# Cross attentions of a four-block transformer kernel: per-head products of value and output matrices, with a direct projection of the attention outputs

**Profile.** How to read it: one execution, slowest core, us unless ns; L and a number is a source line. 1 busy time by engine, 2 the same in 40 slices (tenths; PEclk the granted TensorE clock), 3 DMA queues, 4 the chain that set the end, 5 groups by cost and what they waited for, 6 DMA issues and landing times.

```text
span 753.9 us, 11894 instructions
## 1 busy us (share of the span) xinstructions
PE 678.4 (90%) x4388; PEld 424.5 (56%) x4388; DVE 474.1 (63%) x1096; ACT 421.6 (56%) x641; POOL 318.5 (42%) x223
## 2 busy tenths in 40 slices
PE   2868799999999999879999899999999998878894
PEld 1555445555555554547996565555555543546794
DVE  7787966665766641578874765757665602556775
ACT  3632274555555555226663877778677775232781
POOL 3221561210222000204563769878888884002372
PEclk9977666999999999989999989999999999996898
DMA  9500200000000000303531011201220011000520
GB/s 250 126 1 2 67 1 0 2 14 13 15 2 14 14 14 13 116 24 107 172 72 42 1 46 46 58 14 45 59 58 28 12 38 37 33 1 16 181 72 12
DMA packets 26091, 34.65 MB, mean 46 GB/s; under 512 B 9218, under 2 KB 15922, under 8 KB 26034
## 3 DMA queue, kind: packets, MB, share of 16 engines
q1 hardware_dynamic: 26034, 33.90, 15.6%
HBM read 33.39 MB, written 0.34 MB: 45 GB/s over the span
## 4 chain that ended last, share of the span: by engine, by line
PE 72%; DVE 16%; ACT 6%; issue 3%; POOL 2%; DMA 1%; SPq 0%; DVEq 0%; ACTq 0%; POOLq 0%
PE PS L1897 18%; PE PS L1876 15%; PE PS L1844 9%; PE PS L2044 7%; PE PS L2057 5%; DVE mx L1299 3%; PE PS L1613 3%; PE PS L1605 3%; PE PS L1587 2%; ACT PS L971 1%; PE PS L1912 1%; PE PS L1683 1%; PE PS L1804 1%; ACT P L951 1%; PE PS L1783 1%
## 5 line engine op out<-in xcount | busy, mean ns | idle before, releaser
L1299 DVE TENSOR_REDUCE mx<-PS 128x1 f32<-128x500 f32 (+2 forms) x352 | 209.7, 646 | 104.5 <-PE PS L1844 104.0
L951 ACT ACTIVATE P<-PS 125x896 f32<-125x896 f32 x192 | 168.9, 917 | 117.1 <-PE PS L1876 112.0
L1844 PE MATMUL PS<-Kh,Qh 64*128 64x500 f32 (+1 forms) x448 | 127.5, 382 | 3.9 <-DVE Ql L1283 1.6
L1844 PEld LDWEIGHTS PS<-Kh,Qh 64*128 64x128 f32 x448 | 71.7, 195 | 68.0 <-DVE mx L1299 35.3
L1876 PE MATMUL PS<-Ql,Kh 64*125 64x448 f32 x384 | 99.6, 409 | 1.8 <-ACT PS L971 1.7
L1876 PE MATMUL PS<-Qh,Kh 64*125 64x448 f32 x384 | 88.6, 370 | 0.0
L752 POOL TENSOR_TENSOR wl<-we,wh 128x1024 fp32r<-128x1024 f32 (+1 forms) x16 | 30.2, 1894 | 132.9 <-DVE wh L1396 132.9
L701 POOL TENSOR_TENSOR Kl<-Y,Kh 128x750 fp32r<-128x750 f32 x16 | 29.1, 1827 | 127.4 <-ACT Y L930 112.7
L1897 PE MATMUL PS<-P,craw 125*64 125x448 f32 x384 | 82.8, 552 | 0.0
L1897 PE MATMUL PS<-P,XX 125*64 125x448 f32 x384 | 82.5, 551 | 0.0
L1876 PE MATMUL PS<-Qh,Kl 64*125 64x448 f32 x384 | 79.7, 373 | 0.4 <-DMA Qh<-negT 0.4
(11 more groups left out here) (256 smaller groups left out, 1152.9 us busy)
## 6 DMA issues: line engine op xcount, KB each, us to landing
we<-in_W SPq DMA_DIRECT2D x16, 256.0 KB, 2.8
li2x<-maxima SPq DMA_DIRECT2D x8, 437.5 KB
rden<-inverses SPq DMA_DIRECT2D x28, 112.0 KB, 2.8
Y<-in_ctxT SPq DMA_DIRECT2D x8, 375.0 KB, 6.0
we<-in_gp SPq DMA_DIRECT2D x8, 256.0 KB, 2.6
we<-in_up SPq DMA_DIRECT2D x8, 256.0 KB, 3.1
we<-in_dp SPq DMA_DIRECT2D x8, 256.0 KB, 3.1
craw<-in_ctx SPq DMA_DIRECT2D x1, 2016.0 KB
```

Of the source, the lines that this page charges most:

```text
L951: sc.activation(P[:, n % 2, h2, :, :], PS[0:KP, 2 * h2:2 * h2 + 2, 0:HALF], ACT.Exp, scale=scale) \
L1299: v.tensor_reduce(dst, src, AX.X, ALU.max).then_inc(max_read[t], 1)
L1844: ins = pe.matmul(PS[:, max_bank(b, m, t), k * n:(k + 1) * n], q[:, r * 128:(r + 1) * 128], Kh[64 * t:64 * t + 64, b % 3, o:o + n], start= ...
```

**Timings so far.**

| what | value |
|---|---|
| median of 3 runs | 754.1 us |
| profiled execution: own time / span of the trace | 755.63 / 753.9 us |
| TensorE busy | 678.4 us (90%) |
| VectorE / ScalarE / GpSimd busy | 474.1 / 421.6 / 318.5 us |
| chain that ended last, share of TensorE | 72% |
| granted TensorE clock, mean | 0.934 |
| first cross: last weighing matmul ends; sums spread by `L1974` | 297.57; 298.17 to 299.19 us |
| first cross: the four adds of `L1181` start at | 305.25, 306.20, 307.07, 307.94 us |
| second cross: last weighing matmul starts in a group from 628.56 for 1.72 us; sums spread by `L1978` | 633.33 to 634.32 us |
| before the first cross: three warming matmuls of `L1587`; `hat` (`L1143`) | 84.97 to 89.82 us; 88.36 to 89.48 us |
| before the second cross: six warming matmuls of `L1587`; `hat` (`L1143`) | 403.17 to 407.68 us; 406.32 to 407.68 us |

**Task.**

```python
v = jnp.einsum('btc,hcd->bhtd', yn, wv)                 # first: H=16, D=32
a = softmax(q @ k.T * D ** -0.5)
o = jnp.einsum('bhst,bhtd->bhsd', a, v)
o = o.transpose(0, 2, 1, 3).reshape(..., H * D)
x_out = x + o @ li1_w + li1_b
...
vh = (kv @ Wv).reshape(B, M, 16, 64)                    # second: D=64
out = einsum('bhnm,bhmd->bhnd', softmax(...), vh)
return out.transpose(0, 2, 1, 3).reshape(B, N, 1024) @ Wo + bo
```

**Change tried.** Ahead of each cross attention, 16 matmuls form for every head the product of its value matrix and its 32 or 64 rows of the output matrix, a 64x128 matrix; ScalarE moves them into `wvo`, two heads (h, h + 8) on 128 partitions. The per-head value products after the attention, their moves and the projection in chunks go; instead 8 matmuls per token tile, over 128 partitions each, take `outs` (laid out by tile) to the output. Tile 0 is projected before the last sums are spread, tiles 1 and 2 after that and beside the last inversion, tile 3 after the last division. For the first cross attention the value matrix is transposed on the chip (4 matmuls in place of one), for the second it comes transposed from DRAM. The warming matmuls ahead of the queries go from (3, 6) to (1, 3), those within `outputs` (3, 1) go.

```diff
-            WARM_QUERIES = (3, 6)
+            WARM_QUERIES = (1, 3)
-            WARM_OUTPUTS = (3, 1)
...
+            def transpose_values():
+                for c in range(4):
+                    ins = pe.matmul(PS[:, 2, c * CTX:(c + 1) * CTX], wv_raw[:, c * 128:(c + 1) * 128], fold[:, :],
+                                    start=True, stop=True)
+                ins.then_inc(valuesT_ps, 1)
+
+            def fold_outputs(call, wo):
+                groups = len(WVO_BANKS[call])
+                D = 128 // groups
+                for h in range(HEADS):
+                    h2, hh = divmod(h, PAIRS)
+                    r, c = h % groups, h // groups
+                    ins = pe.matmul(PS[64 * h2:64 * h2 + 64, WVO_BANKS[call][r], hh // groups * C:(hh // groups + 1) * C],
+                                    valuesT[call][D * r:D * r + D, c, :], wo(c)[D * r:D * r + D, :], start=True, stop=True)
+                ins.then_inc(wvo_ps, 1)
+
+            def project_outputs(call, t):
+                pe.wait_ge(o_out, BATCH * call + 2 * t + 2)
+                for hh in range(PAIRS):
+                    ins = pe.matmul(PS[0:TP, 3 + (t + 1) % TILES, 0:C], outs[:, t, 0, hh, :], wvo[:, hh, :],
+                                    start=hh == 0, stop=hh == PAIRS - 1)
+                ins.then_inc(proj_ps, 1)
...
                     weigh(2 * n)
                     weigh(2 * n + 1)
+                pe.wait_ge(wvo_moved, call + 1)
+                pe.wait_ge(negT_ready, BATCH * (call + 1))
+                project_outputs(call, 0)
                 if call == 1:
                     denominators(KPAIRS * BATCH // 2 - 1)
...
                 mm.then_inc(denb_ps, 1)
+                for t in range(1, TILES):
+                    project_outputs(call, t)
-            def outputs(call):
-                ...
...
+            transpose_values()
             key_transposes(0, 0)
...
+            pe.wait_ge(projections_read, 1)
+            fold_outputs(0, lambda c: w_a2[0][:, c * C:(c + 1) * C])
             pe.wait_ge(y_ready, 4)
             to_fm(hat, WARM_QUERIES[0])
             queries(0, wq2, 3 * 16)
             cross(0)
-            outputs(0)
-            project(lambda c, t: tok(big1[:, c, :], t), lambda c: w_a2[0][:, c * C:(c + 1) * C], 4)
             mlp(w_a2, WARM_MLP[1])
...
+            fold_outputs(1, lambda c: w_oL1[:, c, :])
             to_fm(hat, WARM_QUERIES[1])
...
             cross(1)
-            outputs(1)
-            project(lambda c, t: tok(big1[:, c, :], t), lambda c: w_oL1[:, c, :], 8)
```

More of the change, by code:

```diff
@@ L161, in build_program @@
         wkd = sb("wkd", [128, 8, 128])
-        wvd = sb("wvd", [128, HEADS * 64])
+        wvo = sb("wvo", [128, PAIRS, C])
         wk_raw = sb("wk_raw", [128, 4, CTX])
@@ L165, in build_program @@
         lny_g = sb("lny_g", [128, CTX])
-        fold = sb("fold", [CTX, 2, CTX])
+        fold = sb("fold", [CTX, CTX])
         attn_w = sb("attn_w", [128, C])
@@ L236, in build_program @@
             sb3("place_of_Qh", [128, BATCH, HQ])
-            outs = sb3("outs", [128, BATCH, HEADS, SEQ])
+            outs = sb3("outs", [128, TILES, 2, PAIRS, TP])
             sb3("place_of_Kh", [128, 3, HALF_KEYS])
@@ L260, in build_program @@
         combB, acc, tmp = big1, big2[:, 0, :], big2[:, 1:3, :]
+        valuesT = [wk_raw, wq2[:, :].rearrange("p (c k) -> p c k", c=8)]
         w_q1, w_k1, w_v1 = wA[:, 0:512], wA[:, 512:1024], wA[:, 1024:1536]
@@ L304, in build_program @@
         lin_ps = sem("lin_ps")
-        tail_ps = sem("tail_ps")
-        tail_moved = sem("tail_moved")
+        valuesT_ps = sem("valuesT_ps")
+        valuesT_moved = sem("valuesT_moved")
+        wvo_ps = sem("wvo_ps")
+        wvo_moved = sem("wvo_moved")
+        projections_read = sem("projections_read")
         lin_moved = sem("lin_moved")
@@ L402, in of_first_ps @@
             return PS[:, 8 - r:8, 0:HEADS // r * SEQ].rearrange("p r (c q) -> p r c q", q=SEQ)
-        TAIL_BANK = (4, 3)
-        HEAD_TOK = TOK - SEQ
+        WVO_BANKS = ((3, 4, 5, 6), (2, 3))
+        PROJECTED = (3 * TILES, 6 * TILES + 1)
         def lin_bank(j):
@@ L542, in _ @@
             spread_inverses(BATCH - 2, 0)
+            sp.wait_ge(q0_ps, 1)
+            sp.dma_start(valuesT[1], d["L1_WvT"]).then_inc(heads_loaded, 16)
             def load_weights(call, e, j0, j1, loaded):
@@ L587, in _ @@
             load_experts(0)
-            sp.wait_ge(tail_ps, 1)
             for o in range(2):
                 sp.dma_start(wkd[:, :, o * CTX:(o + 1) * CTX], d["L1_Wk"]).then_inc(heads_loaded, 16)
-                sp.dma_start(wvd[o * CTX:(o + 1) * CTX, :], d["L1_Wv"]).then_inc(heads_loaded, 16)
             sp.wait_ge(dn_ps, EXPERTS)
@@ L780, in _ @@
             cross(1)
-            pool.wait_ge(tail_ps, 2)
+            pool.wait_ge(proj_ps, PROJECTED[1])
             zero_pads(1)
@@ L803, in move_lin, with move_wvo @@
                 sc.activation(dst, PS[:, lin_bank(lin.n - 1), 0:n], func, bias=bias).then_inc(lin_moved, 1)
[L805 to L816, removed]
+            def move_wvo(call):
+                groups = len(WVO_BANKS[call])
+                sc.wait_ge(wvo_ps, call + 1)
+                for r, bank in enumerate(WVO_BANKS[call]):
+                    ins = sc.activation(wvo[:, :, :].rearrange("p (k r) c -> p r k c", r=groups)[:, r],
+                                        PS[:, bank, 0:PAIRS // groups * C].rearrange("p (k c) -> p k c", c=C), ACT.Identity)
+                ins.then_inc(wvo_moved, 1)
             def heads_of_keys(call, bank, c):
@@ L1012, in _ @@
             mlp("L0_xattn_a1_", COL_A1_LI2)
-            move_lin(wvd[:, 0:512], 512)
+            sc.wait_ge(valuesT_ps, 1)
+            sc.activation(valuesT[0][:, :, :], PS[:, 2, 0:4 * CTX].rearrange("p (c k) -> p c k", c=4), ACT.Identity) \
+                .then_inc(valuesT_moved, 1)
             keys(0, 0)
@@ L1019, in _ @@
             keys(1, 1)
+            move_wvo(0)
             move_fm([(xn[:, :], "L0_xattn_a2_lnx_g", "L0_xattn_a2_lnx_b")])
@@ L1023, in _ @@
             cross(0, 32 ** -0.5)
-            move_outputs(0)
+            load_table(2, ACT.Gelu)
             mlp("L0_xattn_a2_", COL_A2_LI2)
@@ L1087, in _ @@
                 experts(0, e)
+            move_wvo(1)
             move_fm([(xn[:, :], None, None)])
@@ L1094, in _ @@
             cross(1, 64 ** -0.5)
-            move_outputs(1)
             move_fm([(xn[:, :], None, None)])
@@ L1313, in row_maxima @@
                     v.tensor_copy(negT[:, :], PS[0:HQ_TILES, 4, 0:128]).then_inc(negT_ready, 1)
+                by_head = lambda x: x.rearrange("p (h q) -> p h q", h=PAIRS)
+                outs_of = lambda b: outs[:, b // 2, 0, :, b % 2 * SEQ:b % 2 * SEQ + SEQ]
                 def invert(b):
@@ L1325, in divide @@
                     v.wait_ge(rden_loaded, 32 * (b + 1 + (BATCH - 1) * call))
-                    v.tensor_tensor(outs[:, b, 0:8, :].rearrange("p h q -> p (h q)"), ostage[:, b % 2, :], rden[:, :],
-                                    ALU.mult).then_inc(o_out, 1)
+                    v.tensor_tensor(outs_of(b), by_head(ostage[:, b % 2, :]), by_head(rden[:, :]), ALU.mult).then_inc(o_out, 1)
                 low_queries_of_first()
@@ L1351, in cross @@
                 v.wait_ge(last_inverted, call + 1)
-                v.tensor_tensor(outs[:, BATCH - 1, 0:8, :].rearrange("p h q -> p (h q)"), ostage[:, (BATCH - 1) % 2, :],
-                                rden[:, :], ALU.mult).then_inc(o_out, 1)
+                v.tensor_tensor(outs_of(BATCH - 1), by_head(ostage[:, (BATCH - 1) % 2, :]), by_head(rden[:, :]), ALU.mult).then_inc(o_out, 1)
                 v.wait_ge(o_out, BATCH * (call + 1))
@@ L1465, in fold_key_norm @@
                 g, b = (cols[0:CTX, COLS.index("L0_xattn_a2_lny_" + n):COLS.index("L0_xattn_a2_lny_" + n) + 1] for n in "gb")
[L1466 to L1469, removed]
+                seq(v.tensor_scalar(fold[:, :], ident[0:CTX, 0:CTX], g, None, ALU.mult))
+                seq(v.tensor_scalar(fold[0:1, :], ones64[0:1, :], cols[0:1, COLS.index("L0_xattn_a2_lny_g"):COLS.index("L0_xattn_a2_lny_g") + 1], -1.0, ALU.mult, ALU.mult))
+                v.tensor_copy(fold[:, 0:1], b).then_inc(folded, 1)
             def rest_of_stats():
@@ L1488, in _ @@
             mlp("L0_xattn_a1_li3_b", ta, rest_of_stats, True)
+            v.engine_nop().then_inc(projections_read, 1)
             layernorm(tc_, hat, False, True)
@@ L1771, in queries @@
                 pe.wait_ge(heads_loaded, loaded)
-                pe.wait_ge(folded, 4)
+                pe.wait_ge(folded, 3)
                 pe.wait_ge(lin_moved, lin.n)
+            def transpose_values():
[4 more added lines that the diff above has]
+            def fold_outputs(call, wo):
+                groups = len(WVO_BANKS[call])
+                D = 128 // groups
[11 more added lines that the diff above has]
+                ins.then_inc(proj_ps, 1)
             def key_transposes(b, c):
@@ L2110, in _ @@
```

(23 more changed lines are left out.)

**Outcome.** The kernel now needs 1.2% less time.

| | before | changed |
|---|---|---|
| median | 754.91 us (4 runs, 751.36 to 755.74) | 745.49 us (4 runs, 741.31 to 747.33) |
| ratio, 95% interval | | 0.9876 [0.9843, 0.9909] |
| span of the trace | 753.9 us | 744.3 us |
| TensorE busy | 678.4 us | 669.6 us |
| mean granted clock | 0.934 | 0.940 |

What follows compares the result with a forecast made beforehand. The prediction took the chain ending both cross attentions (TensorE's head products, ScalarE move, projection, VectorE's adds) as the bound. Gains of 7.6 + 1.1 + 0.3 = 9.0 us gave 745.1, taken as 745.5 us, range 740.0 to 751.0.

Steps and rivals of the forecast that it cites:

- Second cross, 7.6 us forecast: End of the second cross attention: tile 3's add starts at 640.8 instead of 648.41, a gain of 7.6 us.
- First cross, 1.1 us forecast: End of the first cross attention: tile 0 delays the spreading by 1.2 us, yet the adds start 1.1 us earlier.
- Ahead of the crosses, 0.3 us forecast: Ahead of both crosses: small matmuls replace warming ones while VectorE makes `hat`; about nothing, perhaps 0.3 us won.
- Clock lost behind the shorter stretch, 0.4 us put aside: Later in the kernel: the shorter dense stretch may cost some clock, so 745.5 us was taken instead of 745.1.
- Sparser work ahead of the first cross holding the clock at half, the way to a slower kernel: In and after the first cross's start: clock held at half costs 14 us, giving 759 us; slower by over 0.5%: 0.06.

**Why the prediction came out right.**

The forecast was 745.5 us (740 to 751), faster; 745.49 us was measured. The main cause of the outcome is that at the end of the second cross the projection was taken off the chain: three of four tiles run beside work that has to be waited for anyway, and the fourth beside VectorE's adds (called the order below). That stretch gave 7.7 of the 9.6 us between the two traces. With all four tiles put after the last division in both crosses and nothing else changed, the kernel took 760.6 us, 1.0085 [1.0055, 1.0114] of the kernel before, though it had as few matmuls as the changed one at 0.9876. With that done in the second cross alone it took 752.8 us, 6.9 us above the changed kernel. The multiplied matrices are what allows the order, since a tile needs no ScalarE move and no second product after the division; without the order they made the kernel slower, not faster.

That total mixes two crosses. Without the order, and with TensorE kept at full clock, the second would by an estimate still have come out 3.2 of the 7.7 us shorter, for the head product and the move that no longer stand behind the division; the order is worth the other 4.5. The first cross loses without the order: its projection grew from 16 matmuls to 32, and from the end of the weighing to the last add it took 14.5 us in place of 10.4 (12.7 by the same estimate at full clock).

That the forecast is met to 0.01 us is luck: the interval of the ratio is 2.5 us wide to either side. The terms add up to 9.0 us where the traces differ by 9.6.

**Second cross, 7.6 us forecast.** Measured 7.7 us from weighing to the last add, which moved from 18.1 us after the weighing to 10.4. The mechanism came as forecast: the first tile (1.9 us) fits TensorE's 1.9 us of waiting for GpSimd's last sum, and the spreading ends 4.0 us after the weighing as before; tiles 1 and 2 are done (636.2 us) before the division (636.4), and the last tile (638.5) before its add at 639.09. The adds start 0.87 us apart.

**First cross, 1.1 us forecast.** Measured 1.3 us to the last add. There TensorE waits for nothing when tile 0 is projected, so that the tile delays the spreading, by 1.1 us measured against 1.2 forecast. With the tile moved behind the spreading the last add came only 0.25 us earlier, because TensorE's four tiles (7.15 us) then set the end; so most of the delay isn't lost.

**Ahead of the crosses, 0.3 us forecast.** Measured 0.31 us at the end of the first cross's weighing. The sixteen small products took 1.18 us ahead of the first cross and 1.59 us ahead of the second, inside VectorE's layer norm. But this agreement of 0.3 us is no proof, and may be luck: in seven traces of the changed kernel and its variants, whose programs are the same up to the first small products, these started between 78.4 and 85.2 us, with the clock of the first 60 us between 0.86 and 1.00.

**Clock lost behind the shorter stretch, 0.4 us put aside.** This step isn't borne out. A loss is there: the projection behind the next layer norm took 4.22 us at a clock of 0.57, before 2.52 us at 1.00. But the whole stretch from the last add to the end came out 0.3 us shorter, 105.2 us in place of 105.5.

**Sparser work ahead of the first cross holding the clock at half, the way to a slower kernel.** It didn't come: over 116 to 140 us both traces were granted 0.80, and the 14 us feared weren't lost. Something like it shows on a small scale. With three warming matmuls in place of one ahead of the queries, the query projections took 3.27 us instead of 5.38 in two traces; but the kernel before, also with three, took 4.95, so the number of warming matmuls alone doesn't decide it. In total the variant with three ahead of the first cross measured 0.9884 [0.9844, 0.9924], no gain shown over 0.9876.

**What the prediction had no term for** is the clock's part in the order. Without tiles beside the inversion TensorE is idle for 3.8 us, the clock falls in that time or right behind it, and the tiles that follow take 2.2 to 2.4 us each on average instead of 1.8. By tile times alone, putting all tiles of the second cross after the last division should have cost 4.8 us; it cost 6.9. With warming matmuls in the idle time the tiles took 1.75 us each again, which puts 2.3 us of it on the clock. For both crosses together 8.5 us were expected by tile times and 15.8 measured; the stretches from weighing to last add account for 12.5, and the other 3 us aren't explained.

The Trainium skill, "TensorE: Matmul & The Clock Gate", section "What's actually happening", says that the throttled level is the default and that activity releases it. The traces agree: with all tiles of the second cross after the division, TensorE was granted 0.62 on average over 630 to 638 us, which hold 3.8 us of idle time, and 1.00 over 638 to 651 us where warming matmuls filled it.

**What to carry to other kernels.**

When the end of a stage is a serial inversion on another engine, list what the next stage can do with the parts that are already done, and change the algebra until a part needs one product only. Here that gained 9.4 us of 755, where the same matmuls, all behind the division, lost 6. Before such a change is judged by "busy time fell by as much as the span", run the new work with all of it after the wait; it tells the two accounts apart in one run. Then read each place by itself: the total was 6 us slower although the second cross came out 0.7 us shorter (17.4 us from weighing to last add, 18.1 before). Put the first piece where TensorE waits anyway, and where it doesn't wait, count the delay against the time at which the last piece is done and not at face value (1.0 us of delay cost 0.25).

**What the runs showed of the hardware.**

**Small matmuls on separate parts of the array.** Groups of TensorE by line and shape in the changed kernel (count of records, busy us, mean ns of one):

```profile
L1790 PE MATMUL PS<-wA,wq 64*64 64x128 f32 x32 | 1.6, 275 | 0.0
L1790 PE MATMUL PS<-li2x,wk_raw 32*64 32x128 f32 x32 | 1.2, 426 | 0.0
```

One record takes 275 or 426 ns on average, but 32 of them only 1.6 or 1.2 us together: they overlap. The 16 products of 32 rows come to 74 ns each at a granted clock of 0.50, where a projection matmul of as many columns over all 128 rows takes 226 ns (7.23 us / 32) at 1.00. The Trainium skill, "TensorE: Matmul & The Clock Gate", section "The mechanism", says that matmuls on different parts of the array run at the same time; the two rows agree.

**The fall of the clock in a short idle time.** With all tiles of the second cross behind the division, TensorE was idle from 630.4 to 634.2 us; the granted clock was 0.97 over 630 to 632 us, 0.50 over 632 to 638 and 1.00 from 640 us on. The loss fell on the first tiles: the first add came 3.8 us behind the start of the tiles, the last two adds 1.75 us apart.

**The spread of one program.** From one trace to another the same program reached the first small products up to 6.8 us apart (78.4 to 85.2 us), where the effect studied is 9.4 us. The earliest had a clock of 1.00 over the first 60 us, the others 0.86 to 0.94; within these the order of the clocks isn't that of the times, so that the clock is likely but not shown to be all of it. Differences of one or two microseconds were therefore read between two points of one trace and not from the totals.
